# Key weights reloaded in two halves, an earlier turn of h, and key sums folded for one matmul

## What was changed

The key weights come back in two halves of the contraction, each as soon as the Strassen product that used its place is done, and the queue issues these loads between the two stores of the next pair's turned h. VectorE turns the first half of that h between two value splits. The sum of the second 64 key rows is moved by ScalarE to the first 64, added on GpSimd, and split into high and low parts that lie one above the other in one tile, so that one matmul over 128 rows sums both. S1 and S3 are split earlier. In the last step the final pair's S1 to S4 are formed between the results of the pair before it, into a free tile (`xb`), and its adjacency is loaded into `blocks`. The first and last steps are also reordered in places that are not shown.

```diff
-        sum_h, sum_l = sb("sum_h", [P, G, nodes], F32R), sb("sum_l", [P, G, nodes], F32R)
+
+        sum_parts, z_space = sb("sum_parts", [P, G, nodes], F32R), sb("z_space", [P, dim])
+        HALF = P // 2
...
+        adj_last = blocks[:, :, :, :, :].rearrange("p j c t b -> p (j c t b)").rearrange("p (t n) -> p t n", n=nodes)
...
+        def staged(j):
+            place = xb[:, 0, :] if is_last(j) else y[:, :]
+            return place.rearrange("p (i k b) -> p i k b", i=P // Q, b=Q)
...
+        def fold_sums(engine, i):
+
+            engine.wait_ge(sum_moved, i + 1)
+            engine.tensor_tensor(w[0:HALF, :, 0, :], w[0:HALF, :, 0, :], w[0:HALF, :, 1, :],
+                                 ALU.add).then_inc(sum_folded, 1)
...
-            def load_n(j):
-                sp.wait_ge(p_psum, PER_PAIR * j + products_done(3, 1))
-                sp.dma_start(n_h[:, :, :].bitcast(F32), n_d[0]).then_inc(n_loaded, 16)
-                sp.dma_start(n_l[:, :, :].bitcast(F32), n_d[1]).then_inc(n_loaded, 16)
+            def load_n(j, p):
+
+                half = slice(2 * (p - 2), 2 * (p - 1))
+                sp.wait_ge(p_psum, PER_PAIR * j + products_done(p, 1))
+                sp.dma_start(n_h[:, half, :].bitcast(F32), n_d[0, :, half, :]).then_inc(n_loaded, 16)
+                sp.dma_start(n_l[:, half, :].bitcast(F32), n_d[1, :, half, :]).then_inc(n_loaded, 16)
...
-                move_h(i + 1)
-                load_n(j)
+                store_blocks(0, 0, h_turned, T * i + NT, h_stored)
+                load_n(j, 2)
+                load_n(j, 3)
+
+                store_blocks(0, 1, h_turned, T * (i + 1), h_stored)
+                load_turned(0, 0, h_moved)
+                sp.wait_ge(h_stored[1], 16 * (i + 1))
+                load_turned(0, 1, h_moved)
...
+                sp.dma_start(adj_last, adj_d[i]).then_inc(adj_loaded, 16)
                 store_out(j, x1)
-                load_adj(i)
...
-                pool.tensor_tensor(sum_l[:, :, :], w[:, :, 0, :], sum_h[:, :, :].bitcast(F32),
+                pool.tensor_tensor(sum_parts[HALF:P, :, :], w[0:HALF, :, 0, :], sum_parts[0:HALF, :, :].bitcast(F32),
                                    ALU.subtract).then_inc(sum_split, 1)
+                pool.wait_ge(sum_split, i + 1)
...
+                low_part(j, S1)
+                low_part(j, S3)
                 split_w(pool, i, 1)
-                for m in (S1, S3, S2, A22, S4):
-                    low_part(j, m)
+                low_part(j, S2)
+                low_part(j, A22)
+                fold_sums(pool, i)
+                low_part(j, S4)
+                pool.wait_ge(part_split, 7 * j + S4)
                 low_sum(i)
...
-                pe.matmul(every, all_ones, sum_h[:, :, :].rearrange("p g n -> p (g n)"), start=True, stop=False)
-                mm = pe.matmul(every, all_ones, sum_l[:, :, :].rearrange("p g n -> p (g n)"), start=False, stop=True)
+                mm = pe.matmul(every, all_ones, sum_parts[:, :, :].rearrange("p g n -> p (g n)"), start=True, stop=True)
...
+                act.wait_ge(sum_folded, i + 1)
+                nc.scalar.activation(sum_parts[0:HALF, :, :], w[0:HALF, :, 0, :], ACT.Copy).then_inc(sum_high, 1)
+
+            def move_sum(i):
                 act.wait_ge(w_summed, G * (i + 1))
-                nc.scalar.activation(sum_h[:, :, :], w[:, :, 0, :], ACT.Copy).then_inc(sum_high, 1)
+                nc.scalar.activation(w[0:HALF, :, 1, :], w[HALF:P, :, 0, :], ACT.Copy).then_inc(sum_moved, 1)
...
+                act.wait_ge(v_psum, T * (i + 1))
+                act.wait_ge(combined, 4 * j + 1)
+                high_part(j, S1)
+                act.wait_ge(combined, 4 * j + 2)
+                high_part(j, S3)
                 relu_norm(0, x_in, i + 1, 2)
                 relu_norm(0, x_in, i + 1, 3)
                 high_v(i, 3)
-                act.wait_ge(combined, 4 * j + 1)
-                high_part(j, S1)
                 act.wait_ge(sum_psum, i)
                 copy_p0(j, 0)
-                act.wait_ge(combined, 4 * j + 2)
-                high_part(j, S3)
                 copy_p0(j, 1)
                 act.wait_ge(combined, 4 * j + 3)
                 high_part(j, S2)
                 high_part(j, A22)
+                move_sum(i)
...
                 combine_s1(j)
                 combine_s3(j)
                 low_v(i, 2)
+                dve.wait_ge(g_stored[1], 16 * (j + 1))
+                turn_h(i + 1, 0)
                 low_v(i, 3)
                 combine_s2(j)
                 sum_z(j, 0)
                 sum_z(j, 1)
                 low_z(j, 0)
+                low_z(j, 1)
                 combine_s4(j)
-                low_z(j, 1)
-                dve.wait_ge(h_done[0], T * (i + 1) + NT)
-                dve.wait_ge(g_stored[1], 16 * (j + 1))
-                turn(0, h_turned)
-                dve.wait_ge(part_split, 7 * j + S4)
-                turn(1, h_turned)
+                dve.wait_ge(part_split, 7 * j + A22)
+                turn_h(i + 1, 1)
                 key_bias_of(i + 1, 0)
-                turn_h(i + 1, 1)
...
+                combine_s1(i)
+                combine_s3(i)
                 layer1_result(j, 2, LAST_AZ_BANK[2], x1)
+                combine_s2(i)
                 layer1_result(j, 3, LAST_AZ_BANK[3], x1)
+                combine_s4(i)
 
             def final_step(i):
                 j = i - 1
                 degrees(j)
-                dve.wait_ge(x2_done, T * j)
-                combine_s1(j)
-                combine_s3(j)
-                combine_s2(j)
-                combine_s4(j)
...
```

More of the change, by code:

```diff
@@ L198, in gnn_layers @@
         sum_taken = sem("sum_taken")
+        sum_moved, sum_folded = sem("sum_moved"), sem("sum_folded")
         sum_high, sum_split = sem("sum_high"), sem("sum_split")
@@ L224, in quarter, with is_last, part_source @@
             return turned[:, g, :, 2 * k:2 * k + 2, :, :].rearrange("p i c t b -> p i (c t) b")
[L226 to L230, removed]
+        def is_last(j):
+            return isinstance(j, int) and j == PAIRS - 1
+        def staged(j):
+            place = xb[:, 0, :] if is_last(j) else y[:, :]
+            return place.rearrange("p (i k b) -> p i k b", i=P // Q, b=Q)
+        def part_source(j, m):
+            return {A11: quarter(0, 0), A12: quarter(0, 1), A22: quarter(1, 1), S3: quarter(1, 0)}.get(m, staged(j))
         def part_blocks(part):
@@ L254, in store_blocks, with load_turned @@
                              blocks[:, :, :, :, :].rearrange("p j c t b -> p (j c t b)")).then_inc(stored[g], 16)
-            def load_turned(k, g, stored, count, moved):
-                sp.wait_ge(stored[g], 16 * count)
+            def load_turned(k, g, moved):
                 for jj in range(P // Q):
@@ L264, in move_h @@
                     store_blocks(0, g, h_turned, T * (i - 1) + NT * (g + 1), h_stored)
-                    load_turned(0, g, h_stored, i, h_moved)
+                    sp.wait_ge(h_stored[g], 16 * i)
+                    load_turned(0, g, h_moved)
             def move_g(j):
@@ L269, in move_g @@
                     store_blocks(1, g, g_turned, T * j + NT * (g + 1), g_stored)
-                    load_turned(1, g, g_stored, j + 1, g_moved)
+                    sp.wait_ge(g_stored[g], 16 * (j + 1))
+                    load_turned(1, g, g_moved)
             def store_t(k, done):
@@ L393, in low_part @@
                 pool.wait_ge(part_high, 7 * j + m)
-                pool.tensor_tensor(part_blocks(part_l[m]), part_source(m), part_blocks(part_h[m]).bitcast(F32),
+                pool.tensor_tensor(part_blocks(part_l[m]), part_source(j, m), part_blocks(part_h[m]).bitcast(F32),
                                    ALU.subtract).then_inc(part_split, 1)
@@ L443, in first_step @@
                 pool.wait_ge(b22_split, 1)
+                pool.wait_ge(mix_split, T1)
+                low_sum(0)
                 mix(wh_raw[1], wh_raw[1], wh_raw[0])
@@ L446, in first_step @@
                 mix(wz_raw[1], wz_raw[1], wh_raw[1])
-                low_sum(0)
-                low_mix(T2)
                 for t in range(NT):
                     low_hT(1, t)
+                low_mix(T2)
                 low_at(0)
@@ L488, in final_step @@
                 low_part(j, A12)
+                for m in (S1, S3, S2, A22):
+                    low_part(j, m)
                 low_at(j)
-                for m in (S1, S3, S2, A22, S4):
-                    low_part(j, m)
+                low_part(j, S4)
             steps(pool, first_step, step, last_step, final_step)
@@ L551, in all_kp @@
                 if not is_first(i):
-                    pe.wait_ge(n_loaded, 32 * (i - 1))
+                    pe.wait_ge(n_loaded, 64 * (i - 1))
                 kp(i, 0)
@@ L703, in last_step @@
                 av(i, 0, LAST_AV_BANK[0])
+                av(i, 1, LAST_AV_BANK[1])
                 sum_weights(i, LAST_SUM_BANK)
-                for t in range(1, T):
```

(47 more changed lines are left out.)

## The program it belongs to

```python
h = jnp.maximum(_layernorm(x), 0.0)                      # layer 0: attention
query, keyt, value = (einsum('bnd,od->bno', h, W) + b for Wq, Wk, Wv)
weight = adj * jnp.exp(einsum('bqd,bkd->bqk', query, keyt))
weight = weight / jnp.sum(weight, axis=2, keepdims=True)
x = x + einsum('bqk,bkd->bqd', weight, value)
h = jnp.maximum(_layernorm(x), 0.0)                      # layer 1: mean over neighbours
agg = einsum('bij,bjf->bif', adj, h) / jnp.maximum(jnp.sum(adj, axis=-1, keepdims=True), EPS)
x = x + relu(einsum('bnf,of->bno', concatenate([h, agg], axis=2), W))
```

## Where the time went without the edit

| | before |
|---|---|
| median of 3 runs | 1995.26 us (1993.11 to 1995.61) |
| profiled execution, its time | 1998.58 us |
| profiled execution, its span | 1996.6 us |
| mean granted TensorE clock | 0.991 |
| TensorE matmuls (PE) busy | 1909.6 us, 96% |
| VectorE (DVE) busy | 1573.3 us, 79% |
| GpSimd (POOL) busy | 1077.1 us, 54% |
| ScalarE (ACT) busy | 858.9 us, 43% |
| DMA | 370.69 MB, mean 186 GB/s |

### Its profile

How to read it: one execution, slowest core, us unless ns; L and a number is a source line. 1 busy time by engine, 2 the same in 40 slices (tenths; PEclk the granted TensorE clock), 3 DMA queues, 4 the chain that set the end, 5 groups by cost and what they waited for, 6 DMA issues and landing times.

```text
span 1996.6 us, 29172 instructions
## 1 busy us (share of the span) xinstructions
PE 1909.6 (96%) x8956; PEld 1577.8 (79%) x8956; DVE 1573.3 (79%) x2649; ACT 858.9 (43%) x1453; POOL 1077.1 (54%) x1066
## 2 busy tenths in 40 slices
PE   8999999999999999999999999999999999999996
PEld 5777888778878778887788787788887788877885
DVE  6888778887777787788877787877887877888765
ACT  4444544344444344443444433444444454434442
POOL 5655555465565465554555554655655655545542
PEclk9999999999999999999999999999999999999998
DMA  6455456555456455465554564555565555655531
GB/s 216 160 199 198 164 185 221 179 183 208 165 189 230 166 192 184 168 215 185 182 204 163 191 224 172 192 187 180 200 205 184 200 174 177 217 186 190 205 124 63
DMA packets 182242, 370.69 MB, mean 186 GB/s; under 512 B 16977, under 2 KB 114257, under 8 KB 166353
## 3 DMA queue, kind: packets, MB, share of 16 engines
q1 hardware_dynamic: 182224, 370.48, 53.7%
HBM read 266.60 MB, written 103.81 MB: 186 GB/s over the span
## 4 chain that ended last, share of the span: by engine, by line
DVE 28%; DMA 22%; POOL 16%; PE 13%; issue 10%; ACT 6%; SPq 3%; DVEq 1%; POOLq 0%; ACTq 0%
DMA turned_store<-blocks 10%; DVE y L1157 6%; DMA out<-x 6%; DMA n_l<-n_store 5%; PE bank L501 4%; PE bank L503 4%; PE bank L502 4%; POOL g_l L394 4%; POOL w_l L237 4%; DVE blocks L1053 3%; DVE y L1203 2%; POOL w L239 2%; POOL rs L373 2%; DVE x L1215 2%; SPq L259 2%
## 5 line engine op out<-in xcount | busy, mean ns | idle before, releaser
L389 POOL TENSOR_TENSOR hT_l<-turned,hT_h 128x512 fp32r<-128x512 f32 x122 | 172.5, 1435 | 284.3 <-ACT hT_h L807 284.3
L1053 DVE STREAM_TRANSPOSE blocks<-h 128x512 f32<-128x512 f32 x252 | 167.3, 693 | 169.7 <-DMA turned_store<-blocks 144.2
L501 PE MATMUL bank<-hT_h,n_h 128*128 128x512 f32 x512 | 204.9, 400 | 46.1 <-DMA n_l<-n_store 46.0
L237 POOL TENSOR_TENSOR w_l<-w,w_h 128x512 fp32r<-128x512 f32 x62 | 80.1, 1292 | 302.6 <-ACT w_h L840 302.6
L385 POOL TENSOR_TENSOR xb<-x_in,bv_b 128x512 f32<-128x512 f32 x128 | 165.9, 1300 | 87.2 <-DVE x L1215 83.0
L502 PE MATMUL bank<-hT_l,n_h 128*128 128x512 f32 x512 | 201.4, 393 | 0.0
L503 PE MATMUL bank<-hT_h,n_l 128*128 128x512 f32 x512 | 201.4, 393 | 0.0
L501 PE MATMUL bank<-wv_h,hT_h 128*128 128x512 f32 x512 | 199.6, 390 | 0.0
L502 PE MATMUL bank<-wv_l,hT_h 128*128 128x512 f32 x512 | 199.6, 390 | 0.0
L503 PE MATMUL bank<-wv_h,hT_l 128*128 128x512 f32 x512 | 199.2, 389 | 0.0
L826 ACT ACTIVATE kz_h<-bank,kp_bias 128x512 fp32r<-128x512 f32 x128 | 86.9, 679 | 260.5 <-PE bank L503 258.5
(11 more groups left out here) (144 smaller groups left out, 5439.1 us busy)
## 6 DMA issues: line engine op xcount, KB each, us to landing
turned_store<-blocks SPq DMA_DIRECT2D x126, 512.0 KB, 3.4
turned<-turned_store SPq DMA_DIRECT2D x504, 128.0 KB, 2.8
x_in<-x SPq DMA_DIRECT2D x32, 1024.0 KB, 5.1
n_h<-t_store SPq DMA_DIRECT2D x31, 1024.0 KB, 5.7
n_l<-t_store SPq DMA_DIRECT2D x31, 1024.0 KB, 7.8
out<-x SPq DMA_DIRECT2D x124, 256.0 KB, 6.6
n_h<-n_store SPq DMA_DIRECT2D x30, 1024.0 KB, 5.8
n_l<-n_store SPq DMA_DIRECT2D x30, 1024.0 KB, 9.1
```

Source lines behind the costliest of these rows:

```text
L237: engine.tensor_tensor(w_l[:, g], w[:, g], w_h[:, g].bitcast(F32), ALU.subtract).then_inc(w_split, 1)
L389: pool.tensor_tensor(by_blocks(hT_l, t), turned_tile(t), by_blocks(hT_h, t).bitcast(F32), ALU.subtract).then_inc(hT_split, 1)
L501: pe.matmul(dst, lh, rh, start=first, stop=False, skip_group_check=more)
L1053: nc.vector.transpose(blocks[:, :, :, t % NT, :].rearrange("p j c b -> p c j b"), h[:, t, :].rearrange("p (c j b) -> p c j b", c=DT, b=Q)) ...
```

## On the chip

The kernel now needs 2.8% less time.

The changed kernel takes 1937.24 us (1935.42 to 1943.41, 8 runs) against 1995.17 us for the kernel before in the same number of runs: a ratio of 0.9717, with an interval of 0.9703 to 0.9731. The profiled execution has a span of 1941.4 us at a granted clock of 0.996. The page's first part for it: busy time of each engine, its share of the span, and instructions.

The account below looks back on a forecast made before the run. TensorE, busy for 1909.6 of 1996.6 us, sets the end, so its idle time counts. Gains of 68 us, less 3 us for late copies and 4 us for new waits, give 1934; start-up makes it 1930 us, range 1912 to 1952.

Parts of the forecast that it names:

- The main term: TensorE's wait per pair for the second half of the reloaded key weights, 46.0 us over 30 pairs: 44 us back.
- The forecast's sentence on how it could end slower: h's turned halves, behind 2 MB of weights, come over 4 us later: near 2005 us; slower by over 0.2%: chance 0.03.
- The earlier splits: S1 and S3 split ahead of the weights, so S2 comes about 0.7 us sooner: 9 us of 12.6 us.
- The fold's term: One matmul fewer per pair saves 32 x 0.23 = 7 us; 3 us off for copies the fifth product wants.
- the place of the copies: Copies for the fifth product come perhaps 0.4 us later, as S4's sum follows the second low z; 3 us taken off.
- The last pair's sums: The final pair's sums, moved between the results, give 5 us of its 7.6 us wait for low parts.
- The start: Reordering at the kernel's start-up gives some 4 us.
- Clock: Behind the key-weight wait the clock sometimes falls; 3 us back of the 0.9% of granted clock that the span lacks.

Follow-up runs that it names:

- the second run of the changed kernel: The changed kernel itself, unaltered, run again as control beside three variants on another chip: 1958.67 us, ratio 0.9698 to the kernel before.

## Looking back

### Why the forecast of 1930 us was right, and which terms were not

The measured 1937.24 us lies in the range of 1912 to 1952 us, 7 us above the likeliest time. The main term was right in mechanism and size; several of the others were not, and that they nearly cancel is luck.

**Main cause.** The kernel got faster because h of the next pair is turned earlier, so that everything behind it in the one DMA queue goes earlier. TensorE's wait for the reloaded key weights, 46.0 us over 30 pairs, is gone from the new trace. The forecast gave 44 us to this and put it down to two edits together, the earlier turn and the weights going ahead of h's second half. Taken apart, they are not equal. With the turn alone the old kernel's time falls to 0.9801 of what it was and the wait is gone, though the weights still go last and whole. (That run also regroups h's stores and loads in the queue, which can account for at most 0.4 of the 5.9 us by which the weights go earlier; the loads in halves were not tried by themselves.) With the queue's order alone it rises to 1.0364: TensorE then waits 110.5 us for h. With the turn alone undone the changed kernel is back at 1.0035 of the kernel before, with 74.3 us of waits for h. The forecast's sentence on how it could end slower, h's halves landing late behind 2 MB of weights, is what these two show; it is the turn that keeps it from happening.

**What the order adds.** With the order alone put back, the weights last again, the changed kernel takes 1984.82 us against 1958.67 us on the same chip, so the order is worth 26 us once the turn is there, though not by what the forecast argued: no wait for the key weights returns. The wait that returns is for VectorE's low part of the key product, 26.0 us in place of 7.3 us. With the weights last, h lands earlier: its last load is issued 13.8 us before the key product is due in place of 9.3 (median of 31 pairs). GpSimd's work on h, and its split of the transposed adjacency right behind, then start earlier too, and that split falls beside the third of the four additions to x that VectorE makes in each pair. This addition takes 1917 ns in the mean in place of 862, the four together 0.94 us more in each pair, close to the 26 us over 31 pairs. So the trace gives the place; that GpSimd's work is what slows the addition was not tried by itself.

**The earlier splits were mis-sized.** S1 and S3, two of layer 1's Strassen sums, are split earlier so that the low part of the third, S2, is ready sooner. The forecast gave this 9 us of the 12.6 us that 28 pairs waited for S2. All 12.6 us went, and undoing these splits alone costs 41 us (2000.01 against 1958.67 us on one chip), of which the wait for S2 is 15.1 us. The waits that grow with it are those for the low parts of the next pair's key product (by 12.0 us) and of z, the product of layer 1 that is then multiplied by the adjacency (by 5.4 us), and for the layer-1 weights (by 5.1 us). That the late S2 causes these, through VectorE's program order, is a reading of the waits; no run separates them. The parts of the gain are not additive: splits, order and turn, each undone alone, cost more together than the whole change gains.

**The fold's term has the wrong sign.** Folding the sums over the keys into one matmul was to save 7 us for 32 matmuls, less 3 us for the copies that come later. With the fold undone, on the same chip, the kernel takes 1940.06 us in place of 1958.67 us: the fold costs 18.6 us net. The two profiled executions differ by 11.7 us, and in them the loss can be placed: from the first product with z on, 24 matmuls of each pair start later than at the pitch of 0.23 us by 19.7 us in all 31 pairs, with the fold undone by 0.6 us; 19 us are lost, against 32 x 0.23 = 7 us saved. What comes late is the low z (8.3 us beyond the pitch ahead of the first product) and the copies ahead of the fifth Strassen product (5.5 us); the rest is in the matmuls right behind these. The move of the sums sits on ScalarE (0.63 us) right before the high parts of z, and the addition on GpSimd (1.73 us) beside the low ones. So VectorE waits 42.8 us for the high z in place of 19.1 us, and a low z takes 1498 ns in place of 1284 ns; no run separates the move from the addition. The forecast had seen the place of the copies ("little slack"), put their delay at 0.4 us and took off 3 us in all; it had no term for the low z, which sits on TensorE's path there.

**Ends.** The last pair's sums, formed earlier, were to give 5 us; what follows the last load of layer-1 weights is 5.4 us shorter: the wait of 7.6 us for the last pair's S1 is gone, that for its low z grew from 2.5 to 5.3 us. The start was to give 4 us and is 3.8 us longer: TensorE's waits in the first 120 us are 18.8 us in place of 12.4 us, among them 4.0 us for a low part of the key product. Neither end was run by itself.

**Clock.** The granted clock rose from 0.991 to 0.996, and matmul busy time fell by 13.4 us, 7 us of which are the matmuls that are gone. The rest, 6 us, was forecast as 3 us; it fits the matmuls of 128x512 that take over 0.56 us in place of 0.39, 87 in the old trace and 54 in the new one, each 0.2 us further from the next.

So the fold missed by 16 to 23 us (4 us forecast as gained, 12 to 18.6 us lost) and the start by 8 us. The splits and the clock gave more than forecast, and the order gave 26 us by a way that was not forecast; as the terms do not add up one by one, how much of the misses each of them made good is not shown.

### What to carry to other kernels

In a queue that is served in program order, a late load is cured where the thing ahead of it is made earlier; moving the load ahead by itself hands the wait to what it overtakes, as here, where the order alone made the kernel 3.6% slower. Before work is taken off the busiest engine and given to an engine that is half idle, look at what that engine does in the same microsecond: 0.6 us of ScalarE ahead of a value that TensorE wants next, and 1.7 us of GpSimd beside the making of it, together cost nearly three times the matmuls that they saved. And undo each part of a bundled change alone, since a gain can hide a part that loses.

### What the runs showed of the hardware

A subtraction on VectorE slows when GpSimd works beside it, if both its inputs lie in SBUF. In the second run of the changed kernel 3 of 64 subtractions for the low z had no work of GpSimd beside them and took 692 ns; the 61 others, nearly all beside GpSimd's split of a Strassen part (A22) or its addition for the fold, took 1292 to 1778 ns, and the mean is 1498. In the kernel before, 32 of the 64 had none beside them and took 680 ns in the mean, the other 32 took 834 to 1289 ns, and the mean is 776. The subtraction for the low part of the value, of the same size but with one input in PSUM, never took over 693 ns in that second run, though 54 of its 128 lay wholly beside work of GpSimd:

```profile
L1092 DVE TENSOR_TENSOR v_l<-bank,v_h 128x512 fp32r<-128x512 f32 x128 | 86.6, 676 | 26.2 <-ACT v_h L828 26.2
```

The Trainium skill, "GPSIMD Engine Reference", section Specifications, says that GpSimd's SBUF interfaces are shared with VectorE, with contention for VectorE instructions that have two SBUF inputs. By that rule the low z should slow beside GpSimd and the low part of the value not, and the trace agrees: 1292 to 1778 ns against at most 693 ns.

The kernel before took 1995 us in the first group of runs, and 2023 and 2020 us in the two groups of experiments, on two different chips (the first group's chip is not on record). That spread is larger than the 18.6 us of the fold, so such variants can only be compared side by side.
